# Layer-2 keys of rounds 2 and 3 turned by DMA instead of TensorE, in a four-layer gated cross-attention kernel

## The chip, the cores and the metric

One Trainium2 chip, all 8 cores, one program on each; each core works on one batch row and the cores exchange nothing. The metric is device time in microseconds (us) of the slowest core. Each core has five instruction queues: TensorE (PE in the profile; PEld are its weight loads), VectorE (DVE), ScalarE (ACT), GpSimd (POOL) and SyncE (SP), which here only issues DMAs. Each queue runs its instructions in order; between queues the program synchronises by semaphores written by hand.

## The reference, cut to what matters

Four layers run in sequence on a state `x` of 128 tokens by 256 per batch row; each adds a gated cross-attention and a gated feed-forward. The change touches what happens during layer 1's cross-attention (called C in the kernel) and what layer 2's cross-attention (E) needs. Layer 2 attends from the tokens of a row to the context of **all** eight rows, with quantised keys:

```python
kv = (cond @ Wkv + bkv).reshape(1, -1, 2, H, hd)
k, v = (kv[:, :, 0], kv[:, :, 1])
...
q = _fq_sym(q, axis=-1)
k = _fq_sym(k, axis=-1)      # per key and head: s = max|k|/127, round(k/s)*s
attn = jnp.einsum('bhqd,bhkd->bhqk', q, k)
```

`H` is 16 heads, `hd` is 16. The keys don't depend on `x`, so the kernel prepares them long before layer 2 starts. Layer 1's cross-attention, in the middle of which this falls, projects queries, keys and values in two sets (own tokens and context), normalises each head, does softmax attention on 8 groups of 4 head-columns, rounds to fp8 steps and multiplies by a weight `wproj` of 4096 by 256:

```python
cat = jnp.concatenate([core, xout], axis=-1)
catq = _div_clamp_fp8(cat, proj_smooth)
return jnp.einsum('bsi,oi->bso', catq, wproj) * (proj_in_scale * proj_w_scale)
```

## The kernel before, in words

The layers' halves are named A to H: A and B are layer 0, C and D layer 1, E and F layer 2, G and H layer 3. Each has one function per engine (`C_tensor`, `C_scalar`, ...), and each engine runs them in that order.

**Layer-2 keys.** The 1024 context tokens are 8 blocks of 128, taken two at a time in 4 rounds (0 to 3). Round r goes like this: TensorE projects keys and values of two blocks into two PSUM banks (`E_project`, line 1393); VectorE finds the quantisation step and the rounded keys (`E_keys`); GpSimd multiplies them back (`E_scaled_keys`, line 1468, flag `E_kts`). The float32 result is then split in three bf16 parts, high, middle and low, which are laid beside each other in the bf16 tile `E_kstack`, 128 tokens by 2 blocks of 1024 columns: ScalarE casts the high part (`E_high`, line 1435, recorded at line 1439), GpSimd subtracts (`E_rest_of_high`, recorded at line 1478), ScalarE casts the middle part (`E_middle`, recorded at line 1443), GpSimd subtracts once more and writes the low part (`E_low`, line 1483, flag `E_kstacks`). Then TensorE transposes 16 pieces of 128 by 128 into PSUM banks 7 and 6 (`E_turn_keys`, line 1431, flag `E_kturned`, one count per block), and ScalarE copies each bank to the tile `E_kT` (`E_keys_T`, line 1448, flag `E_kTs`). There is one `E_kstack`, so `E_high` of a round waits until the round before has been turned.

**Where the rounds stand.** Rounds 0 and 1 lie in layer 0's feed-forward and at the start of C. Round 2 is turned by TensorE just before C's slots, and copied out by ScalarE in slot 0; round 3 is turned in slot 3 (`last_keys` of `C_tensor`, line 902) and copied in slot 3 of `C_scalar` (line 976). GpSimd writes the low part of round 3 in its slot 2 (line 1009).

**Layer 1's slots.** C handles 8 units u of four 128-column groups each, written out by hand as slots (`C_slots`, line 799): in slot n each engine does its stages in the listed order, a stage with lag k for unit n - k. TensorE's list is `project_k`, `next_q`, `project_v`, `turn_k`, `scores` (lag 2), `weigh` (lag 4), `turn_p` (lag 3), `out_` (lag 6), `turn_q` (lag 1), then the layer-2 extras. `weigh(0)` writes PSUM bank 6 and `out_` bank 7, the two banks that the layer-2 keys went through, so `weigh(0)` waits for the copy of the last keys (`E_kTs` 8 of 8). `out_(0)` waits for the weight `C_proj`. VectorE's part of a slot is the statistics of each head (`head_variances`, line 732), the maximum of the scores (`largest`, line 1064), the rounding (`rounded`, lines 1075 to 1077 and 744 to 746) and, in the first slots, the scaled inputs (`scaled_input`, lines 1039 to 1046). ScalarE's are `normed_q` (line 941), `q_T` (line 958), `exps` (line 966), `p_T` (line 974).

**Loads.** SyncE sends all DMAs, in the order of lines 2033 to 2052. `C_proj`, 4 MB, lies in SBUF over `E_kstack` (the tile `back`), so it may be sent only when the last round has been turned:

```python
sp.wait_ge(x_done.sem, x_done.at(LB))
send("C_q")
send("D_small")
sp.wait_ge(E_kturned.sem, E_kturned.at(NB - 1))
send("C_proj")
```

Behind it wait the weights of layer 1's feed-forward (`D_attention`, `D_ffn`) and everything later.

Of the kernel before, what the change touches and what calls it, by code (L numbers as in the profile page):

```python
# [28 lines left out]
P = 128  # L29
NB = 8  # L30
# [55 lines left out]
def program(nc, t, out):  # L86
    with ExitStack() as ctx:
# [70 lines left out]

        loads = {}

        def group(name):
            loads[name] = [sem("in_" + name), []]

        def load(name, dst, src, columns=None):
            src = t[src]
# [639 lines left out]

        def C_tensor(pe):
            E_turn_keys(pe, 1)
            C_cross_values(pe, 0)
            turn_x(pe, LC, P_BANK)
            C_turn_k(pe, 0)  # L810
            E_project(pe, 3)

            def project_k(u):
                if u >= 2 and brings(u):
                    if u == 2:
                        loaded(pe, "C_k")
                        pe.wait_ge(C_scaled.sem, C_scaled.at(1))
                    pe.wait_ge(C_vdone.sem, C_vdone.at(brings(u) - 1))
                    C_project(pe, KV_BANK, 2, wC["k"], 512 * (brings(u) % 2)).then_inc(C_k.sem, 1)

            def project_q(u):
                if u == 0:
                    loaded(pe, "C_qx")
                    pe.wait_ge(C_scaled.sem, C_scaled.at(0))
                if u == 4:
                    loaded(pe, "C_q")
                    pe.wait_ge(C_scaled.sem, C_scaled.at(3))
                if u >= 2:
                    pe.wait_ge(C_qns.sem, C_qns.at(u - 2))
                C_project(pe, Q_BANK[u % 2], cross(u), wC["qx" if cross(u) else "q"], 1024 * quad(u) + 512 * (u % 2)).then_inc(C_q.sem, 1)  # L830

            def next_q(u):
                if u:
                    project_q(u)

            def project_v(u):
                if u >= 2 and brings(u):
                    if u == 2:
                        loaded(pe, "C_v")
                        pe.wait_ge(C_scaled.sem, C_scaled.at(2))  # L840
                    pe.wait_ge(C_kns.sem, C_kns.at(brings(u)))
                    C_project(pe, KV_BANK, 3, wC["v"], 512 * (brings(u) % 2)).then_inc(C_v.sem, 1)

            def turn_k(u):
                if brings(u):
                    pe.wait_ge(C_qTs.sem, C_qTs.at(u - 1))
                    C_turn_k(pe, brings(u))

            def turn_q(u):
                if u == 0 or brings(u):  # L850
                    pe.wait_ge(C_kTs.sem, C_kTs.at(brings(u) if u else 0))
                else:
                    pe.wait_ge(C_qTs.sem, C_qTs.at(u - 1))
                pe.wait_ge(C_qns.sem, C_qns.at(u))
                for h in range(4):
                    last = nc.tensor.transpose(PS[:, T_BANK, h * P:(h + 1) * P], C_[u % 2]["qn"][:, h, :], ident[:])
                last.then_inc(C_qturned.sem, 1)

            def scores(u):
                kT = C_kxT if cross(u) else C_kT  # L860
                pe.wait_ge(C_qTs.sem, C_qTs.at(u))
                if u:
                    pe.wait_ge(C_exp.sem, C_exp.at(u - 1))
                for h in range(4):
                    last = nc.tensor.matmul(PS[:, S_BANK, h * P:(h + 1) * P], C_[u % 2]["qT"][:, h, :],
                                            kT[:, 4 * quad(u) + 2 * (u % 2) + h // 2, :], start=True, stop=True)
                last.then_inc(C_scores.sem, 1)

            def turn_p(u):
                pe.wait_ge(C_ps.sem, C_ps.at(u))  # L870
                if u:
                    pe.wait_ge(C_pTs.sem, C_pTs.at(u - 1))
                else:
                    pe.wait_ge(C_kns.sem, C_kns.at(1))
                for h in range(4):
                    last = nc.tensor.transpose(PS[:, P_BANK, h * P:(h + 1) * P], C_[u % 2]["p"][:, h, :], ident[:])
                last.then_inc(C_pturned.sem, 1)

            def weigh(u):
                v = C_vx if cross(u) else C_vs  # L880
                pe.wait_ge(C_pTs.sem, C_pTs.at(u))
                pe.wait_ge(C_vdone.sem, C_vdone.at(pair(u)))
                if u == 0:

                    pe.wait_ge(E_kTs.sem, E_kTs.at(NB - 1))
                if u:
                    pe.wait_ge(C_oread.sem, C_oread.at(u - 1))
                for h in range(2):
                    last = nc.tensor.matmul(PS[:, O_BANK, h * D:(h + 1) * D], v[:, 4 * quad(u) + 2 * (u % 2) + h, :],
                                            flat(C_[u % 2]["pT"][:, 2 * h:2 * h + 2, :]), start=True, stop=True)  # L890
                last.then_inc(C_o.sem, 1)

            def out_(u):
                if u == 0:
                    loaded(pe, "C_proj")
                pe.wait_ge(C_cats.sem, C_cats.at(u))
                for h in range(4):
                    last = nc.tensor.matmul(PS[:, OUT_BANK, 0:D], C_[u % 2]["cat"][:, h, :], wC["proj"][:, 4 * block_of(u) + h, :],  # L898
                                            start=u == 0 and h == 0, stop=u == ROUNDS - 1 and h == 3)
                last.then_inc(C_out.sem if u == ROUNDS - 1 else C_outs.sem, 1)  # L900

            def last_keys(u):
                if u == 3:
                    E_turn_keys(pe, 3)

            def values(u):
                if u == 5:
                    E_turn_value_most(pe)
                if u == 6:
                    E_spread_values(pe)  # L910

            project_q(0)
            C_cross_keys(pe, 1)
            C_cross_values(pe, 1)
            E_turn_keys(pe, 2)
            C_slots([(0, project_k), (0, next_q), (1, project_v), (1, turn_k), (2, scores), (4, weigh), (3, turn_p), (6, out_), (1, turn_q),
                     (0, last_keys), (3, values)])

        C_outs = flag("C_outs", 8)

        def C_scalar(act, ch):
# [54 lines left out]
            def last_keys(u):  # L976
                if u == 0:
                    C_v_out(act, 1)
                    E_keys_T(act, 2)
                    E_high(act, 3)  # L980
                if u == 1:
                    E_middle(act, 3)
                if u == 3:
                    E_keys_T(act, 3)

            C_slots([(1, v_out), (1, k_T), (2, exps), (3, p_T), (1, q_T), (0, normed_q), (0, last_keys)])

# [341 lines left out]
        E_ROUNDS = NB // 2  # L1329
# [40 lines left out]
        E_kread, E_vread = flag("E_kread", 4), flag("E_vread", 4)  # L1370
        E_krounded = flag("E_krounded", 4)
        E_kts, E_khi, E_kus, E_kmid, E_kstacks = flag("E_kts", 4), flag("E_khi", 4), flag("E_kus", 4), flag("E_kmid", 4), flag("E_kstacks", 4)
        E_kturned, E_kTs = flag("E_kturned", 8), flag("E_kTs", 8)
        E_vmax, E_vall, E_vqs = flag("E_vmax", 4), flag("E_vall", 2), flag("E_vqs", 2)
        E_vturned, E_vdiagonal, E_vspread = flag("E_vturned"), flag("E_vdiagonal"), flag("E_vspread")
        E_top = follow(C_max, HE)
# [43 lines left out]

        def E_turn_keys(pe, r):
            pe.wait_ge(E_kstacks.sem, E_kstacks.at(r))
            if r < E_ROUNDS - 1:

                pe.wait_ge(E_kread.sem, E_kread.at(r + 1))
                pe.wait_ge(E_vread.sem, E_vread.at(r + 1))
            else:
                pe.wait_ge(E_kTs.sem, E_kTs.at(2 * r - 1))
            for b in range(2):
                for tt in range(TE):  # L1430
                    last = nc.tensor.transpose(PS[:, E_TB[b], :].bitcast(BF16)[:, tt * P:(tt + 1) * P],
                                               E_kstack[:, HE * b + 2 * tt:HE * b + 2 * tt + 2].rearrange("p a b c -> p (a b c)"), ident_b[:])
                last.then_inc(E_kturned.sem, 1)

        def E_high(act, r):
            act.wait_ge(E_kts.sem, E_kts.at(r))
            if r:
                act.wait_ge(E_kturned.sem, E_kturned.at(2 * r - 1))
            nc.scalar.copy(E_kstack[:, :, 0, :], heads(E_kt, 2 * HE)).then_inc(E_khi.sem, 1)

        def E_middle(act, r):
# [3 lines left out]
        def E_keys_T(act, r):  # L1445
            for b in range(2):
                act.wait_ge(E_kturned.sem, E_kturned.at(2 * r + b))
                nc.scalar.copy(E_kT[:, :, (2 * r + b) * P:(2 * r + b + 1) * P],
                               PS[:, E_TB[b], :].bitcast(BF16).rearrange("p (t k) -> p t k", t=TE)).then_inc(E_kTs.sem, 1)

        def E_clear(pool, ch):
            pool.wait_ge(x_done.sem, x_done.at(LD))
# [132 lines left out]
        def E_tensor(pe):  # L1585
# [10 lines left out]
                last = nc.tensor.transpose(PS[:, E_MISC, :].bitcast(BF16)[:, tt * P:(tt + 1) * P],  # L1596
                                           E_stack[:, 2 * tt:2 * tt + 2].rearrange("p a b c -> p (a b c)"), ident_b[:])
            last.then_inc(E_qturned.sem, 1)
            pe.wait_ge(E_kTs.sem, E_kTs.at(NB - 1))
            pe.wait_ge(E_qTs.sem, E_qTs.at())  # L1600
            pe.wait_ge(E_qTs_odd.sem, E_qTs_odd.at())

# [424 lines left out]
        def _(sp):  # L2027
# [8 lines left out]
            sp.wait_ge(x_done.sem, x_done.at(LB))  # L2036
            send("C_q")
            send("D_small")
            sp.wait_ge(E_kturned.sem, E_kturned.at(NB - 1))
            send("C_proj")  # L2040

            sp.wait_ge(C_q.sem, C_q.at(3))
# [176 lines left out]
```

## Time and profile before

| what | us |
| --- | --- |
| median of 3 runs | 280.71 |
| lowest and highest run | 279.33, 282.13 |
| the profiled execution | 281.31 |
| span of its slowest core (core 2), first to last instruction | 279.5 |
| spans of all cores | 272.2 to 279.5 |
| busy on core 2: PE, DVE, ACT, POOL | 214.5, 178.8, 139.7, 95.0 |

The span is a little shorter than the execution's own time, because it counts from the first to the last recorded instruction. Busy shares are means over the whole program; what a change in one stage is worth is read from that stage. Times inside the program below count from the start of the span of the core named.

### The profile page before, as it was taken

Reading aid. Unit: us, or ns where it says so; the run is one execution under the profiler, and the core shown is the slowest. Engines: PE = TensorE matmul, PEld = TensorE weight load, DVE = VectorE, ACT = ScalarE, POOL = GpSimd, SP = SyncE. Lnnn points to the kernel's source line nnn. Section 1 sums busy time; section 2 is a strip of 40 time slices with the busy share of each in tenths; the row PEclk is TensorE's granted clock in tenths of the full one; section 3 lists DMA queues with packets and bytes.
Section 4 is the critical chain, followed back from the end, with each engine's and each line's share of the span. In section 5 each row is a group of like instructions: output and inputs, shape, how many; then the busy total and the mean of one; then the engine's idle time right before and its main releaser. Section 6 shows DMA issues by size and latency. Waiting matters only on the chain.

```text
span 279.5 us, 4123 instructions; the slowest of 8 cores (272.2 to 279.5 us)
## 1 busy us (share of the span) xinstructions
PE 214.5 (77%) x1433; PEld 156.8 (56%) x1440; DVE 178.8 (64%) x478; ACT 139.7 (50%) x313; POOL 95.0 (34%) x138
## 2 busy tenths in 40 slices
PE   0748776968994999978678899883777648969696
PEld 0537554736552656657556888661344435844595
DVE  5416888997999776996794153137999923373012
ACT  1204688486186688666201157403799940614420
POOL 4050133304654444553432850014667711001100
PEclk9968979999999799999999799888599975995779
DMA  5998993005200079899200891000000000000000
GB/s 133 243 330 297 310 326 161 2 0 209 107 2 0 0 253 312 280 305 366 116 0 0 261 366 58 0 0 2 0 0 4 1 2 0 0 2 0 0 0 19
DMA packets 7669, 31.22 MB, mean 112 GB/s; under 512 B 1993, under 2 KB 3666, under 8 KB 5346
## 3 DMA queue, kind: packets, MB, share of 16 engines
q1 hardware_dynamic: 7650, 30.98, 33.9%
q8 instruction: 11, 0.18, 0.3%
q14 instruction: 8, 0.07, 0.1%
HBM read 30.84 MB, written 0.13 MB: 111 GB/s over the span
## 4 chain that ended last, share of the span: by engine, by line
PE 38%; DVE 36%; ACT 12%; issue 6%; DMA 5%; POOL 2%; SPq 1%; POOLq 0%; DVEq 0%; ACTq 0%
PE PS L240 16%; DVE small L1700 5%; DMA E_kv<-in_E_kv 5%; DVE C_stats L732 2%; ACT front L1268 2%; PE PS L1408 2%; PE PS L898 2%; PE PS L1947 2%; DVE front L1707 2%; PE PS L1244 2%; SPq L2031 1%; DVE front L1828 1%; DVE front L793 1%; DVE front L1075 1%; DVE front L746 1%
## 5 line engine op out<-in xcount | busy, mean ns | idle before, releaser
L240 PE MATMUL PS<-back,front 128*128 128x512 f32 (+1 forms) x52 | 26.0, 637 | 3.7 <-DVE front L793 3.0
L1408 PE MATMUL PS<-E_kv,ctxT 128*128 128x256 f32 x64 | 17.8, 427 | 6.6 <-DMA E_kv<-in_E_kv 5.9
L1650 ACT ACTIVATE front<-PS,small 128x1024 f32<-128x1024 f32 x16 | 19.2, 1203 | 2.8 <-POOL small L1670 2.5
L1700 DVE TENSOR_REDUCE small<-PS 128x1 f32<-128x1024 f32 x16 | 19.3, 1220 | 2.0 <-PE PS L1607 1.8
L966 ACT ACTIVATE front<-PS,C_top 128x128 f32<-128x128 f32 x32 | 11.3, 365 | 15.4 <-DVE C_top L1064 15.4
L1408 PEld LDWEIGHTS PS<-E_kv,ctxT 128*128 128x128 f32 x64 | 13.4, 217 | 9.6 <-issue 7.5
L740 POOL TENSOR_TENSOR C_rstd<-C_rstd,minus_half 128x4 f32<-128x4 f32 x12 | 12.4, 1032 | 15.4 <-DVE C_rstd L737 15.4
L240 PEld LDWEIGHTS PS<-back,front 128*128 128x128 f32 x52 | 10.1, 211 | 12.8 <-issue 11.5
L240 PE MATMUL PS<-front,back 128*128 128x128 f32 (+1 forms) x103 | 15.4, 313 | 1.3 <-ACT back L557 0.7
L898 PE MATMUL PS<-back,front 128*128 128x256 f32 x64 | 15.3, 382 | 1.2 <-POOL front L1025 1.2
L240 PEld LDWEIGHTS PS<-front,back 128*128 128x128 f32 (+1 forms) x104 | 13.8, 214 | 2.3 <-issue 0.8
L941 ACT ACTIVATE front<-PS,C_offset,C_rstd 128x128 f32<-128x128 f32 x32 | 12.2, 485 | 5.3 <-POOL C_offset L1007 5.3
L201 POOL TENSOR_TENSOR rstd<-moments,eps 128x1 f32<-128x1 f32 x4 | 0.8, 190 | 40.2 <-DVE moments L192 40.2
L224 ACT COPY xT<-PS 128x256 f32<-128x256 f32 x5 | 1.9, 372 | 24.8 <-PE PS L219 24.8
L1670 POOL TENSOR_SCALAR small<-small,ln 128x1 f32<-128x1 f32 x16 | 10.1, 632 | 10.9 <-DVE small L1700 10.8
L240 PEld LDWEIGHTS PS<-E_vq,front 128*128 128x128 bf16 x128 | 4.3, 97 | 16.6 <-ACT front L1644 15.5
L898 PEld LDWEIGHTS PS<-back,front 128*128 128x128 f32 x64 | 11.6, 190 | 3.3 <-POOL front L1025 2.0
L1607 PE MATMUL PS<-E_kT,front 128*128 128x512 bf16 x27 | 10.5, 478 | 3.2 <-ACT front L1638 1.6
L240 PE MATMUL PS<-E_vq,front 128*128 128x16 bf16 x128 | 5.8, 171 | 9.3 <-ACT front L1644 9.3
L1025 POOL TENSOR_TENSOR front<-front 128x512 f32<-128x512 f32 x8 | 9.6, 1204 | 9.4 <-DVE front L746 9.4
L1707 DVE TENSOR_SCALAR front<-front 128x1024 bf16<-128x1024 f32 x16 | 10.9, 686 | 1.5 <-ACT front L1650 1.5
L1018 POOL TENSOR_TENSOR front<-front,C_sum 128x512 f32<-128x512 f32 x8 | 8.3, 1039 | 9.9 <-DVE C_sum L1068 9.9
(360 smaller groups left out, 578.6 us busy)
## 6 DMA issues: line engine op xcount, KB each, us to landing
back<-in_C_proj SPq DMA_DIRECT2D x1, 4096.0 KB, 17.1
back<-in_C_qx SPq DMA_DIRECT2D x1, 2048.0 KB, 25.4
back<-in_C_q SPq DMA_DIRECT2D x1, 2048.0 KB, 9.5
back<-in_F_w SPq DMA_DIRECT2D x2, 1024.0 KB
front<-in_B_gate SPq DMA_DIRECT2D x1, 1024.0 KB, 15.7
front<-in_B_up SPq DMA_DIRECT2D x1, 1024.0 KB, 16.1
front<-in_B_down SPq DMA_DIRECT2D x1, 1024.0 KB, 17.7
back<-in_C_kx SPq DMA_DIRECT2D x1, 1024.0 KB, 17.5
```

The costliest lines, as they stand in the source:

```text
L240: last = nc.tensor.matmul(dst, a, b, start=n == 0, stop=n == len(pairs) - 1)
L740: return nc.gpsimd.tensor_tensor(C_rstd[:, n, :], C_rstd[:, n, :], minus_half[:, 0:4], ALU.pow)
L898: last = nc.tensor.matmul(PS[:, OUT_BANK, 0:D], C_[u % 2]["cat"][:, h, :], wC["proj"][:, 4 * block_of(u) + h, :], start=u == 0 and h == 0, ...
L941: last = nc.scalar.activation(C_[u % 2]["qn"][:, h, :], PS[:, Q_BANK[u % 2], h * P:(h + 1) * P], ACT.Identity, scale=C_rstd[:, 1 + u % 2, ...
L966: last = nc.scalar.activation(C_[u % 2]["p"][:, h, :], PS[:, S_BANK, h * P:(h + 1) * P], ACT.Exp, bias=C_top[:, u % 2, h:h + 1], accum_out ...
L1025: nc.gpsimd.tensor_tensor(c["cat"], c["t"], c["m"], ALU.subtract).then_inc(C_cats.sem, 1)
L1408: nc.tensor.matmul(PS[:, bank, b * D:(b + 1) * D], ctxT[:, 2 * r + b, k, :], wE_kv[:, k, half * D:(half + 1) * D], start=k == 0 and b == 0 ...
L1607: last = nc.tensor.matmul(PS[:, E_SCORES[u % 3] + n, :], E_qT[:, u % 2, u // 2, :], E_kT[:, u // 2, n * 512:(n + 1) * 512], start=True, st ...
L1650: nc.scalar.activation(E_e[:, u % 2], two(E_SCORES[u % 3]), ACT.Exp, scale=small[:, u:u + 1], bias=small[:, 48 + u:49 + u], accum_out=smal ...
L1670: nc.gpsimd.tensor_scalar(small[:, 48 + u:49 + u], small[:, 80 + u:81 + u], small[:, 32 + u:33 + u], ln_255[:], ALU.mult, ALU.add).then_in ...
L1700: nc.vector.tensor_reduce(small[:, 80 + u:81 + u], two(E_SCORES[u % 3]), AX.X, ALU.max).then_inc(E_top.sem, 1)
L1707: nc.vector.tensor_scalar(E_pb[:, u % 2], E_e[:, u % 2], MAGIC, MAGIC - 1.0, ALU.add, ALU.subtract).then_inc(E_pbs.sem, 1)
```

## The change

Rounds 0 and 1 stay as they are. For rounds 2 and 3 TensorE no longer transposes and ScalarE no longer copies; instead SyncE, once GpSimd has written the low part, issues two DMAs per round, each of which transposes one block of `E_kstack` (128 by 1024, bf16) straight into `E_kT` in SBUF. Their completion is counted on four existing load semaphores, whose first count (16) stands for the load and whose next (32) for the keys. `E_high` of round 3 on ScalarE now waits for round 2's two DMAs; `weigh(0)` waits only for rounds 0 and 1 to be out of PSUM; E's scores on TensorE wait for all four DMAs; and SyncE sends `C_proj` when all four have landed.

```diff
+        ALSO_KEYS = ["A_k", "A_q", "A_v", "E_bias"]
...
-            loads[name] = [sem("in_" + name), []]
+            loads[name] = [sem("in_" + name + ("_E_keys_landed" if name in ALSO_KEYS else "")), []]
...
                 if u == 0:
-                    pe.wait_ge(E_kTs.sem, E_kTs.at(NB - 1))
+                    pe.wait_ge(E_kTs.sem, E_kTs.at(3))
...
-            def last_keys(u):
-                if u == 3:
-                    E_turn_keys(pe, 3)
...
             C_cross_values(pe, 1)
-            E_turn_keys(pe, 2)
             C_slots([(0, project_k), (0, next_q), (1, project_v), (1, turn_k), (2, scores), (4, weigh), (3, turn_p), (6, out_), (1, turn_q),
-                     (0, last_keys), (3, values)])
+                     (3, values)])
...
                 if u == 0:
                     C_v_out(act, 1)
-                    E_keys_T(act, 2)
                     E_high(act, 3)
                 if u == 1:
                     E_middle(act, 3)
-                if u == 3:
-                    E_keys_T(act, 3)
...
+        E_keys_landed = [(loads[name][0], 16 * len(loads[name][1]) + 16) for name in ALSO_KEYS]
...
         def E_high(act, r):
             act.wait_ge(E_kts.sem, E_kts.at(r))
-            if r:
+            if 0 < r < 3:
                 act.wait_ge(E_kturned.sem, E_kturned.at(2 * r - 1))
+            if r == 3:
+                act.wait_ge(*E_keys_landed[0])
+                act.wait_ge(*E_keys_landed[1])
...
+        def E_turn_keys_by_dma(sp, r):
+            sp.wait_ge(E_kstacks.sem, E_kstacks.at(r))
+            for b in range(2):
+                keys = (2 * r + b) * P
+                sp.dma_start_transpose(E_kT[:, :, keys:keys + P], E_kstack[:, HE * b:HE * b + HE].rearrange("p a b c -> p (a b c)")).then_inc(
+                    E_keys_landed[2 * r - 4 + b][0], 16)
...
-            pe.wait_ge(E_kTs.sem, E_kTs.at(NB - 1))
+            for landed in E_keys_landed:
+                pe.wait_ge(*landed)
...
             send("D_small")
-            sp.wait_ge(E_kturned.sem, E_kturned.at(NB - 1))
+            E_turn_keys_by_dma(sp, 2)
+            E_turn_keys_by_dma(sp, 3)
+            sp.wait_ge(E_kturned.sem, E_kturned.at(3))
+            for landed in E_keys_landed:
+                sp.wait_ge(*landed)
             send("C_proj")
```

## Rows read from the trace of the kernel before

**Rows 1.** The cores of the profiled execution: span, mean granted TensorE clock.

```profile
core 2: 279.5 us, clock 0.902
```

**Rows 2.** Stretches of core 2: us, busy by engine (instructions), clock, DMA share, GB/s.

```profile
73.00:87.00 14.00, 12.81 (x59) 7.19 (x58) 13.31 (x57) 8.97 (x16) 7.13 (x10) 1.00 0.01 2
87.00:97.00 10.00, 7.04 (x33) 4.12 (x32) 9.06 (x39) 5.21 (x17) 5.74 (x8) 0.83 0.00 0
115.00:126.00 11.00, 8.92 (x48) 6.71 (x46) 10.69 (x32) 6.63 (x25) 6.57 (x10) 1.00 0.99 309
```

**Rows 3.** The chain that ended last, core 2: start, us, what.

```profile
100.77 1.82 ACT E_kT L1448 x2
102.73 1.10 PE PS L889 x4
```

**Rows 4.** TensorE's timeline, core 2: start, us, line, operation, idle before and releaser.

```profile
83.43 1.06 PE L865 MATMUL PS<-C_cross_kv,front 128*128 128x128 f32 x8
91.02 3.60 PE L240 MATMUL PS<-back,front 128*128 128x512 f32 x4 [2.96 <-DVE front L793]
...
96.67 1.06 PE L1431 MATMUL PS<-ident_b,back 128*128 128x128 bf16 x16
97.56 3.65 PE L240 MATMUL PS<-back,front 128*128 128x512 f32 x8
101.05 1.05 PE L865 MATMUL PS<-C_cross_kv,front 128*128 128x128 f32 x8
...
115.24 1.89 PE L898 MATMUL PS<-back,front 128*128 128x256 f32 x8
...
117.41 1.88 PE L240 MATMUL PS<-back,front 128*128 128x512 f32 x4
```

**Rows 5.** VectorE's timeline, core 2, in the same form.

```profile
88.92 0.69 DVE L1064 TENSOR_REDUCE C_top<-PS 128x4 f32<-128x512 f32 x1
...
99.53 0.89 DVE L732 BATCH_NORM_STATS2 C_stats<-PS 128x6 f32<-128x128 f32 x4 [1.10 <-PE PS L240]
...
109.51 0.69 DVE L1064 TENSOR_REDUCE C_top<-PS 128x4 f32<-128x512 f32 x1 [0.22 <-PE PS L865]
...
121.24 0.88 DVE L732 BATCH_NORM_STATS2 C_stats<-PS 128x6 f32<-128x128 f32 x4
```

**Rows 6.** ScalarE's timeline, core 2, in the same form.

```profile
79.21 1.95 ACT L1448 COPY E_kT<-PS 128x1024 bf16<-128x1024 bf16 x2
81.01 0.67 ACT L1439 CAST back<-back 128x512 bf16<-128x512 f32 x1
81.53 0.83 ACT L958 ACTIVATE front<-PS,C_col 128x512 f32<-128x512 f32 x1
...
100.61 1.98 ACT L1448 COPY E_kT<-PS 128x1024 bf16<-128x1024 bf16 x2
```

**Rows 7.** GpSimd's timeline, core 2: the low parts of rounds 2 and 3.

```profile
72.71 1.16 POOL L1483 TENSOR_TENSOR back<-back 128x512 bf16<-128x512 f32 x1 [0.73 <-ACT back L1443]
...
90.56 1.15 POOL L1483 TENSOR_TENSOR back<-back 128x512 bf16<-128x512 f32 x1
```

**Rows 8.** SyncE's timeline, core 2: when the weight is issued.

```profile
97.75 0.33 SPq L2031 DMA_DIRECT2D back<-in_C_proj  x1
```

**Rows 9.** DMA issues, core 2: count, KB each, us from issue to landing.

```profile
back<-in_C_proj SPq DMA_DIRECT2D x1, 4096.0 KB, 17.1
out<-X SPq DMA_DIRECT2D x1, 128.0 KB, 1.7
```

**Rows 10.** What line 898 (`out_`) waited for on core 0: us, times.

```profile
  DMA back<-in_C_proj: 0.2, 1
```

**Rows 11.** SP's DMA queue, core 2 (72 to 75; 0 to 3.5; whole): packets, MB, share.

```profile
q1 hardware_dynamic: 82, 0.04, 4.7%
...
q1 hardware_dynamic: 285, 0.26, 29.0%
...
q1 hardware_dynamic: 7650, 30.98, 33.9%
```

More of the change, by code:

```diff
@@ L1372, in program @@
         E_kts, E_khi, E_kus, E_kmid, E_kstacks = flag("E_kts", 4), flag("E_khi", 4), flag("E_kus", 4), flag("E_kmid", 4), flag("E_kstacks", 4)
-        E_kturned, E_kTs = flag("E_kturned", 8), flag("E_kTs", 8)
+        E_kturned, E_kTs = flag("E_kturned", 4), flag("E_kTs", 4)
+        E_keys_landed = [(loads[name][0], 16 * len(loads[name][1]) + 16) for name in ALSO_KEYS]
         E_vmax, E_vall, E_vqs = flag("E_vmax", 4), flag("E_vall", 2), flag("E_vqs", 2)
@@ L1422, in E_turn_keys @@
             pe.wait_ge(E_kstacks.sem, E_kstacks.at(r))
[L1423 to L1428, printed above, removed]
+            pe.wait_ge(E_kread.sem, E_kread.at(r + 1))
+            pe.wait_ge(E_vread.sem, E_vread.at(r + 1))
             for b in range(2):
```

## The prediction, made before the change was run

> **What bounds the kernel now.** I first read the list of cores: core 2 sets the time with a span of 279.5 us [rows 1], and the profiled execution took 281.31 us, 0.6 above the median of 280.71. Only the stretch from round 2's low part to the end of layer 1's slots is touched, so the next view is the busy time by stretch [rows 2]. The reader should see that VectorE is full: 13.31 of 14.00 us, 9.06 of 10.00, and later 10.69 of 11.00. Until 97 us what TensorE or ScalarE saves therefore buys next to nothing. The chain that ended last shows the one place where the keys themselves bind [rows 3]: ScalarE's two copies of round 3 take 1.82 us of it and release `weigh(0)` on TensorE (line 889). The timelines then give each engine's order and what its idle time waited for.
>
> **What is removed.** Two bursts of 16 transposes and two pairs of copies.
> - *Round 3 on TensorE:* the burst is 1.06 us long and the next projection starts 0.89 us after it began [rows 4]. That projection feeds VectorE's statistics at 99.53 us, which waited 1.10 us for it [rows 5], so VectorE moves forward by 0.89 us.
> - *Round 3 on ScalarE:* the copies take 1.98 us [rows 6]. Without them `weigh(0)` can follow the scores of unit 2, which began at 101.05, lasted 1.05 and now begin 0.89 earlier: 101.2 in place of 102.73, so TensorE gains 1.5 us.
> - *What follows:* the maximum at 109.51 us waited 0.22 us for TensorE [rows 5]. VectorE can now be there 0.89 + 0.22 = 1.1 us earlier and TensorE 1.5; the smaller holds, **1.1 us**. From there VectorE is the full engine and carries it on.
> - *Round 2:* the same burst and a pair of copies of 1.95 us [rows 6], booked at nothing. What hides them is VectorE's work up to 97 us; were VectorE not full, up to 0.9 + 1.95 us would be there to gain.
>
> **What is added.** Four transposing DMAs, two to a round. No row shows one, so I bound X, the time from the low part's end until both have landed. The start-up and completion of a DMA is at most the 1.7 us of the output's store [rows 9]. For the data I assume pieces of one row of a 128-column block, 256 bytes: 2 x 1024 pieces on 16 engines are 128 to an engine. The queue's rows give the time of a packet as share x stretch x 16 / packets [rows 11]: 4.7% of 3 us gives 27.5 ns (0.5 KB each), 29.0% of 3.5 us gives 57 ns (0.9 KB), 33.9% of the whole span gives 198 ns (4 KB). So X is 1.7 + 3.5 = 5.2, 1.7 + 7.3 = 9.0 or 1.7 + 25.4 = 27.1 us. The floor is half a megabyte at the rate of the weight, 4 MB in 17.1 us: 2.1 + 1.7 = 3.8 us. I take **5.2 us**, as its packets are nearest to 256 bytes in size, and keep 3.8 and 27.1.
>
> Against the DMA stands the price of what it replaces: 16 blocks cost 1.06 us of TensorE and 1.98 us of ScalarE, 0.19 us a block [rows 4, 6]. The Trainium skill, VectorE: DVE Perf Modes, section "The three transpose paths", goes further against this change: it gives a 128 by 128 bf16 block 390 ns on TensorE and 1309 ns by DMA. The trace has TensorE's half of that cheaper, and no run here shows the other half yet; taken block by block the rule would make a round 16 x 1.309 = 20.9 us as an estimate, and the sum +26 us in place of -1.1.
>
> **The new waits.**
> - *`E_high` of round 3 on ScalarE* waits for round 2's DMAs. The low part ends at 72.71 + 1.16 = 73.9 us [rows 7], so they land at 79.1. `E_high` stood at 81.01 behind the copies that began at 79.21 [rows 6]; without them it comes at 79.2, so it waits for nothing. Queued behind it are `q_T(0)` and with it TensorE's scores at 83.43 [rows 4], then `normed_q(1)`, `E_middle` and the first exponentials; GpSimd's next subtraction waits for it too. With 0.67 us for itself and 0.83 for `q_T(0)` [rows 6] it may start at 81.9, X = 8.0, before those scores are late.
> - *`C_proj` on SyncE* goes when round 3's DMAs have landed, in place of right behind TensorE's burst: 90.56 + 1.15 = 91.7 us [rows 7] + 5.2 = 96.9, where it was 97.75 [rows 8]. Its 17.1 us [rows 9] put it down at 114.0, formerly 114.85. `out_(0)` stood at 115.24 [rows 4] and is now wanted at 114.1. That is just in time, as it was: on core 0 `out_` already waited 0.2 us for it [rows 10]. Behind `C_proj` on SyncE stand only the feed-forward's weights, which nobody needs before layer 1's slots are over. `C_q` and the small loads are issued ahead of the transposes; from 73 to 87 us the DMA share is 0.01 [rows 2], so the first pair finds an empty queue.
> - *TensorE's four waits ahead of layer 2's scores* cost nothing; the keys have landed a whole feed-forward earlier.
>
> **Sum.** -1.1 us: 281.3 becomes 280.2 for the profiled execution and 280.7 becomes **279.6 us** for the median.
>
> **How much room there is.** If `C_proj` lands late, TensorE stands at `out_(0)`, and behind it `turn_q(5)` and the projection at 117.41, which ends at 119.29 and is read by VectorE at 121.24 [rows 4, 5]. So 1.95 us of standing is covered: the whole gain stays up to X = 5.3 + 1.95 = 7.25 us, and the change breaks even 1.1 us later, at X = 8.35. Near there a second price starts: at 91.02 us TensorE came back from 2.96 us of idleness and four matmuls took 3.60 us, against 1.88 for four like them at 117.41 [rows 4]; the granted clock of that stretch is 0.83, where its neighbours show 1.00 [rows 2], so part of it ran at 1.2 in place of 2.4 GHz. A stand of 3 us may so cost 1.7 us more.
>
> **Rivals.**
> 1. *The weight comes late, slower.* The mechanism is the wait just described; X decides, from 8.35 us. With 57 ns a packet X is 9.0, and with both DMAs of a round one behind the other, each with its own start-up, 10.7. Then the change costs X - 8.35 + 1.7 = 2.4 to 4.1 us: 283.1 to 284.8 us, middle 284. For it: `C_proj` has no room today on cores 0 and 2. Against it: the queue is empty and no HBM is involved. Chance 0.30, two thirds of it above +2.8 us.
> 2. *Transposes cost many times a copy, much slower.* At 198 ns a packet X is 27.1. Round 2 lands at 101.0; ScalarE stands at `E_high`, and scores end at 101.0 + 0.67 + 0.83 (`q_T`) + 1.06 = 103.5 [rows 4, 6] in place of the 88.92 at which VectorE wants them [rows 5]: 14.6 us. Round 3 then begins at 106.3 and the weight lands at 106.3 + 27.1 + 17.1 = 150.5 against 129.8 wanted, another 20.7 - 1.95 + 1.7. In all +35, 316 us. By X = 20.9 + 1.7 the same steps give 10.1 + 15.9 = +26, 307 us; that is the skill's rule above. Against it: the other two packet rows. Chance 0.07.
> 3. *Hidden anyway.* X lies between 7.25 and 8.35, or VectorE, full from 115 to 126 us, closes its small gaps and gives the 1.1 us back. 280.7 us, chance 0.13.
>
> The forecast keeps 0.50. That the change doesn't do what it says I leave out: each removed instruction is gone from its queue.
>
> **How the numbers follow.** The range starts at the forecast less the 1.4 us by which a run lies below the median, 278.2, and reaches to rival 1's top plus as much, 286.2. It leaves out rival 2 (0.07) and about 0.09 at the edges; ends of X up to 10.7 are in it, 27.1 isn't. This kernel's measurement tells about 1% (2.8 us) from no change. Faster by more needs 1.7 us beyond the sum, which only scatter gives: 0.05. Slower is two thirds of rival 1 and rival 2: 0.27. Within: 0.68.
>
> **What would show it.** Line 1431 with 32 matmuls in place of 64 and line 1448 with 4 copies in place of 8; the transposes' time from issue to landing near 3 to 5 us; `C_proj` issued near 97 us; line 898 not waiting, or under 2 us, for the DMA of `C_proj`; `weigh(0)` near 101 us; line 1439's last instance not waiting for a DMA. A weight issued after 100 us, a long wait at line 898 and half the clock behind it would be rival 1; ScalarE standing at line 1439 for 10 us or more would be rival 2. The prediction is wrong if X exceeds 8.35 us, or if the 1.1 us is seen at 109 us and gone at the end of C.

## The result, and the profile after

The changed kernel takes 283.1 us in the median of 19 runs, the kernel before 280.35 in the median of 19 runs: a ratio of 1.0078, interval 1.0049 to 1.0107. The ratio leaves out the runs in which one half of the chip ran at a lower clock, and the medians keep them, so that their quotient of 1.0098 is a little higher. It is slower by 0.8%, where the prediction had it 1.1 us faster. The profiled execution took 282.24 us.

The cores again first, the slowest being core 2 as before [rows 1]:

```profile
core 2: 280.4 us, clock 0.884
```

Its span is 0.9 us longer, and its mean granted clock went from 0.902 to 0.884. Next the steps that the prediction named, beside [rows 8, 9]: SyncE's timeline on core 2 (start, us, what), and then its DMA issues (count, KB each, us from issue to landing):

```profile
91.73 2.61 SPq L1450 DMA_TRANSPOSE E_kT<-back  x2
96.25 0.34 SPq L2034 DMA_DIRECT2D back<-in_C_proj  x1
```

```profile
back<-in_C_proj SPq DMA_DIRECT2D x1, 4096.0 KB, 17.6
E_kT<-back SPq DMA_TRANSPOSE x4, 3.2
```

The transposing DMAs of round 3 are issued at 91.73 us, and 4.5 us later both have landed and the weight goes out, 1.5 us earlier than before. In TensorE's timeline on core 2 (start, us, line, operation, idle before and releaser) the saved time is there, and then it is gone:

```profile
101.01 1.03 PE L891 MATMUL PS<-front,C_cross_kv 128*128 128x256 f32 x4
...
114.00 1.89 PE L900 MATMUL PS<-back,front 128*128 128x256 f32 x8
...
122.45 0.60 PE L858 MATMUL PS<-ident,front 128*128 128x128 f32 x4
125.15 1.34 PE L867 MATMUL PS<-front 128*128 128x128 f32 x8 [2.10 <-ACT front L955]
126.28 1.92 PE L891 MATMUL PS<-front 128*128 128x256 f32 x4
127.99 1.06 PE L878 MATMUL PS<-ident,front 128*128 128x128 f32 x4
128.84 2.17 PE L900 MATMUL PS<-back,front 128*128 128x256 f32 x8
...
139.63 2.04 PE L891 MATMUL PS<-front 128*128 128x256 f32 x4 [2.07 <-DVE front L1069]
```

`weigh(0)` begins at 101.01 (102.73 before [rows 3]), `out_(0)` at 114.00 and without a wait (115.24 before [rows 4]): 1.24 us ahead. Then TensorE stands 2.10 us ahead of `scores(6)` (line 867), and what follows takes nearly twice its usual time: `weigh` 1.92 us instead of 1.03, four transposes 1.06 instead of 0.60. The same again behind a second stand of 2.07 us ahead of `weigh(6)`. The same rows of the kernel before, core 2 and then core 0 (lines are two or so lower there):

```profile
126.14 1.16 PE L865 MATMUL PS<-front 128*128 128x128 f32 x8 [2.09 <-ACT front L958]
127.13 1.03 PE L889 MATMUL PS<-front 128*128 128x256 f32 x4
...
138.94 1.10 PE L889 MATMUL PS<-front 128*128 128x256 f32 x4 [2.07 <-DVE front L1075]
...
126.45 2.03 PE L865 MATMUL PS<-front 128*128 128x128 f32 x8 [2.10 <-ACT front L958]
128.27 1.86 PE L889 MATMUL PS<-front 128*128 128x256 f32 x4
```

Both stands were there before, equally long; behind both core 2 ran at full speed, while core 0 ran at half behind the first. The stretch from 126 to 152 us of core 2 (us, busy by engine, clock, DMA share, GB/s), before and then after:

```profile
126.00:152.00 26.00, 20.39 (x108) 16.70 (x109) 18.30 (x39) 6.80 (x25) 8.74 (x8) 1.00 0.34 127
```

```profile
126.00:152.00 26.00, 21.97 (x96) 17.82 (x95) 16.82 (x35) 5.83 (x22) 8.24 (x7) 0.87 0.28 106
```

TensorE is busier with fewer matmuls, at a granted clock of 0.87 instead of 1.00: part of it at 1.2 GHz in place of 2.4. I call it a fall where `weigh`, 1.03 to 1.10 us at full speed, takes 1.17 us or more behind a stand. With C the time from the end of VectorE's addition that closes B to the end of the one that closes C (line 227; on core 2 of the kernel before 64.37 and 151.92 us), the eight cores of the two profiled executions read:

| kernel | C by core, us | falls at the first, second stand |
| --- | --- | --- |
| before | 89.9 89.7 87.5 87.6 89.7 87.5 87.5 89.8 | 4, 1 |
| after | 88.1 88.1 88.1 89.0 88.8 88.1 88.7 88.2 | 8, 6 |

Before, a core with a fall at the first stand needs 2.2 us more for C than one without. After, every core falls. A long C is not by itself a late end, though. From the end of B to VectorE's last addition the four cores that fell at the first stand before took 210.7 to 211.6 us, cores 2, 3 and 5, which did not fall, 212.8 to 213.0, and core 6 210.4: behind C the four needed only 121.0 to 121.8 us, cores 2, 3 and 5 125.4. After, seven of the eight that fell needed 125.4 to 126.3 us behind C, and only core 5 121.9.

### The profile page after: what moved, and what is told of

It is laid out like the page before. It is cut to its first block, busy times and chain, and to the rows that moved or that the text cites. A ratio compares the mean times of both kernels' runs of the same rounds, so it can differ in the third digit from the quotient of the medians.

```text
span 280.4 us, 4061 instructions; the slowest of 8 cores (274.5 to 280.4 us)
## 1 busy us (share of the span) xinstructions
PE 215.6 (77%) x1401; PEld 158.0 (56%) x1408; DVE 178.8 (64%) x478; ACT 136.3 (49%) x309; POOL 95.0 (34%) x138
## 2 busy tenths in 40 slices
DMA packets 11893, 32.27 MB, mean 115 GB/s; under 512 B 6217, under 2 KB 7890, under 8 KB 9570
## 4 chain that ended last, share of the span: by engine, by line
PE 39%; DVE 37%; ACT 10%; issue 6%; DMA 4%; POOL 2%; SPq 1%; POOLq 0%; DVEq 0%; ACTq 0%
PE PS L242 15%; DVE small L1703 5%; DMA E_kv<-in_E_kv 4%; PE PS L1403 3%; DVE C_stats L734 3%; ACT front L1262 2%; PE PS L900 2%; PE PS L1950 2%; DVE front L1710 2%; PE PS L1238 2%; DVE front L748 1%; DVE front L1069 1%; SPq L2034 1%; DVE front L1831 1%; DVE C_moments L737 1%
## 5 line engine op out<-in xcount | busy, mean ns | idle before, releaser
L242 PE MATMUL PS<-back,front 128*128 128x512 f32 (+1 forms) x52 | 25.3, 622 | 3.7 <-DVE front L795 3.0
L742 POOL TENSOR_TENSOR C_rstd<-C_rstd,minus_half 128x4 f32<-128x4 f32 x12 | 12.4, 1034 | 14.4 <-DVE C_rstd L739 14.4
L900 PE MATMUL PS<-back,front 128*128 128x256 f32 x64 | 16.0, 394 | 0.9 <-POOL front L1019 0.9
```

The lines of the kernel that those rows point to most:

```text
L242: last = nc.tensor.matmul(dst, a, b, start=n == 0, stop=n == len(pairs) - 1)
L742: return nc.gpsimd.tensor_tensor(C_rstd[:, n, :], C_rstd[:, n, :], minus_half[:, 0:4], ALU.pow)
```

## Experiments

Three theories. **A**: the removed TensorE and ScalarE work had kept TensorE's clock up, and half the clock behind the two stands is the loss. **B**: the DMAs disturb other transfers or engines (the page has 6217 packets under 512 bytes where it had 1993). **C**: half the clock is the loss, but which stand makes it fall depends on when the stand comes, so any shift moves it. Each run is compared with runs of the kernel before in its own sitting; their medians were 280.46 to 280.70 us.

**Bursts back.** Sixteen idle transposes at each of the two old places on TensorE, the rest as after.

```diff
+            idle_turns()   # ahead of the slots
...
+            def last_keys(u):
+                if u == 3:
+                    idle_turns()
```

> The changed kernel with TensorE's two bursts of 16 transposes put back where they stood, on the identity instead of the keys and read by nobody; the keys still come by DMA and ScalarE copies nothing. Theory A (the clock): the saving of 1.1 us is there at 114 us, but TensorE, with 32 transposes less and ahead of ScalarE, stands still more, its granted clock falls in the last third of layer 1's slots, and that costs more than was saved. Then with the bursts back the slots take 87.5 us or less from the end of layer 0 to the end of the slots (changed kernel 88.1 to 89.0), the granted clock from 126 to 152 us is back near 0.97 (changed kernel 0.92 over the cores), and the time is 279.5 to 280.5 us, ratio to the kernel before 0.997 to 1.001. Theory B (the DMAs: the transposes or the weight sent 1.5 us earlier disturb other transfers): nothing of this, ratio 1.006 to 1.010. Theory C (the shift: what stands where in time decides where the clock falls, not how much TensorE does): the bursts put TensorE back by 0.9 us, ratio 1.000 to 1.006, clock of 126 to 152 us in between.

Measured: 281.25 us, 1.0033 (1.0000 to 1.0065). Work was added, and about half of the loss went; 5 and 2 cores fall. The DMAs are all still there, and the interval only just reaches the 1.006 at which B begins; A missed by a little, C fits.

**Copies back.** ScalarE's four copies at their old places, from `E_kT` into a tile not yet in use, `weigh(0)` waiting for them.

```diff
+                    idle_copies(0)   # slot 0, ahead of E_high
...
+                if u == 3:
+                    idle_copies(2)
```

> The changed kernel with ScalarE's four copies put back where they stood, from keys of round 0 into a tile that is free by then, and weigh of unit 0 waiting for the last of them; TensorE's bursts stay away. Theory A: most of the saving of 1.1 us at 109 to 114 us is gone (it came from weigh of unit 0 no longer waiting), TensorE is idle even more, ratio 1.006 to 1.014. Theory B: like the changed kernel without ScalarE's share of the gain, 1.008 to 1.012. Theory C: TensorE's late waits stand where they stood before, so the clock falls as before and the ratio is 0.998 to 1.003.

Measured: 280.96 us, 1.0020 (0.9988 to 1.0052); 3 and 2 cores fall. So TensorE's own bursts are not needed for it: A, at 1.006 to 1.014, missed, B missed too, and C held.

**Both stands filled.** Four idle matmuls ahead of `scores(6)` and of `weigh(6)`, in the kernel after and in the kernel before.

```diff
+                if u == 6:
+                    keep_clock(Q_BANK[0], 4)   # in scores, and in weigh
```

> The changed kernel with four matmuls that nobody reads (128 by 256, float32, about 0.43 us each) put on TensorE ahead of the scores of unit 6 and four ahead of weigh of unit 6, where it stood idle for 2.10 and 2.07 us, into a PSUM bank that is free by then. Theory A: the granted clock from 126 to 152 us returns to 0.98 to 1.00 on every core, the stretch from the end of layer 0 to the end of layer 1's slots takes 86.4 to 87.0 us, ratio to the kernel before 0.990 to 0.997. Theory B: no change against the changed kernel, ratio 1.006 to 1.010. Theory C: the clock falls elsewhere, ratio 1.000 to 1.006.

> The kernel before with the same eight matmuls at the same two places. Theory A: the cores that took 89.7 to 89.9 us for that stretch go to 87.5 like the others, ratio 0.993 to 0.998, and the changed kernel with the matmuls is 0.8 to 1.5 us faster than this one, which would be the DMA's own worth with the clock held. Theory B: no gain here, ratio 0.999 to 1.002, and the changed kernel with the matmuls slower than this one by 2 to 3 us. Theory C: ratio 0.998 to 1.004.

Measured: 279.22 us, 0.9951 (0.9922 to 0.9979) with the change; 280.24 us, 1.0005 (0.9975 to 1.0036) without. The transposing DMAs are all there in the first of them, so B is out. No core falls in either; C is 86.5 to 87.0 us with the change and 87.5 to 88.0 without. So the change's own worth in C is 1.0 us, once the clock is held. For the kernel before, A's gain did not come: its cores with the long C got shorter ones, but the next stage (from VectorE's addition 3.4 us behind C to the end of layer 1's feed-forward) took 31.0 to 31.4 us on all eight, where the four with the long C had had 29.7.

**Which stand.** The kernel after once more, with the first fill alone, and with the second alone, in one sitting.

> The kernel after, unchanged, in the same sitting as its two variants below. If the loss belongs to the kernel: ratio 1.005 to 1.011 again, mean granted clock of the cores near 0.896 where the kernel before has 0.910. If it belonged to the sitting: ratio 0.999 to 1.004 and a mean clock of 0.905 or more, and then what the bursts and copies put back seemed to recover is open again.

> The kernel after with the first fill alone: four idle matmuls ahead of scores(6), where TensorE stood 2.10 us at 123 us. Theory A (half the clock behind an idle gap is what is lost): with the gap of 2.07 us ahead of weigh(6) left, the fall comes there instead, and C keeps part of the loss: C 87.2 to 88.0 us (86.6 with both fills, 88.1 to 89.0 with none), ratio 0.997 to 1.004. Rival (the first fall decides all that follows): C 86.6, ratio 0.992 to 0.998.

> The kernel after with the second fill alone: four idle matmuls ahead of weigh(6). The first gap stays and the matmuls behind it run at half the clock. Theory A: C 87.2 to 88.3 us, ratio 0.999 to 1.007, so that the two fills of the earlier run share its gain. Rival (only the last gap matters, as its fall lasts into the next stage): C 86.6 to 87.0, ratio 0.992 to 0.998.

Measured: 282.46 us, 1.0071 (1.0043 to 1.0100), 7 and 7 cores falling, so the loss belongs to the kernel; 279.07 us, 0.9935 (0.9910 to 0.9960); and 282.38 us, 1.0043 (1.0017 to 1.0070), 6 and 0 cores. The first stand alone decides, as far as the runs tell it; A's even split missed, the rival held. TensorE on core 4 with the first fill (line 234 is the fill):

```profile
123.20 1.89 PE L234 MATMUL PS<-had 128*128 128x256 f32 x8
125.46 1.16 PE L870 MATMUL PS<-front 128*128 128x128 f32 x8 [0.37 <-ACT front L958]
126.46 1.03 PE L894 MATMUL PS<-front 128*128 128x256 f32 x4
...
138.26 1.10 PE L894 MATMUL PS<-front 128*128 128x256 f32 x4 [2.07 <-DVE front L1072]
```

The second stand is as long as ever, 2.07 us, and with nothing fallen at the first this core runs on at full speed; three others fall there, but `weigh` takes only 1.17 to 1.32 us, at most 0.3 longer. C is 86.4 to 87.0 us.

**All gaps filled**, up to the start of layer 1's feed-forward, in both kernels (two matmuls ahead of `weigh(7)`, one ahead of `out_(7)`, one behind the transposes of the feed-forward's input).

> The kernel after with the two fills of the run above (four idle matmuls ahead of scores(6) and of weigh(6)) and three more later: two ahead of weigh(7), one ahead of out_(7), one behind the transposes of layer 1's feed-forward, where TensorE idles 1.19, 0.77 and 0.72 us. With the first two fills alone C took 86.6 us, but the stretch behind it took 31.3 us on five of eight cores and 29.7 on three, its projection 5.3 or 3.8 us. Theory A (the lost microsecond is lost to half the clock, wherever an idle gap puts it): 29.7 on all cores, C still 86.6 to 87.0, about 277.7 us, ratio 0.987 to 0.993. Theory C (the fall only moves on to the next gap): the next stage pays, 279 us again, ratio 0.993 to 0.998.

> The kernel before with the same five fills. Theory A, with the clock held in C and behind it what is left between this kernel and the one above is the change's own worth: 0.9 to 1.0 us slower than the one above, C 87.5 to 88.0 us against 86.6 to 87.0, about 278.7 us, ratio 0.990 to 0.996. Rival (the transposes by DMA bring nothing by themselves, the first pair of fills fell well by chance): within 0.3 us of the run above.

Measured: 278.99 us, 0.9949 (0.9917 to 0.9980), and 279.55 us, 0.9960 (0.9923 to 0.9996). C is 86.3 to 87.1 against 87.4 to 88.0, the change's 1 us again. In the kernel after the later fills bought nothing more, and A's 277.7 us missed: the stage behind C still took 31.3 us on five cores of eight, as it did in the kernel before. There the other three took 28.0 us, less than any core without these fills, so they may have bought something; 0.9960 and the 1.0005 of two fills have overlapping intervals. Over the whole program the two intervals overlap, so the 0.6 us between them is not told apart from none.

**Twice the DMA**, with both stands filled: each pair issued again when it has landed.

```diff
+            for b in range(2):
+                sp.wait_ge(*E_keys_landed[2 * r - 4 + b])
+            for b in range(2):
+                sp.dma_start_transpose(...)   # the same again
```

> The kernel after with the first two fills, and every pair of transposing DMAs issued twice, the second pair when the first has landed (the same data again). X, the time from the low part's end until the keys may be used, goes from 4.5 to about 8 us. The prediction's working: C_proj is issued 3.5 us later and lands at about 117.5, out_(0) stands 3.5 us, 1.95 of it covered, so C is 1.0 to 1.6 us longer than with the fills alone (87.6 to 88.2 against 86.6), up to 1.7 more where the clock falls behind the stand; 280.5 to 282 us, ratio 0.999 to 1.006. Rival 1 of the prediction taken at its word (break-even at X = 8.35): no slower than the kernel before. Rival (the weight has slack that the trace does not show): C 86.6, ratio 0.993 to 0.997. E_high of round 3 waits until about 82, at the edge of its room.

Measured: 286.39 us, 1.0193 (1.0143 to 1.0243), outside every case. SyncE and TensorE on core 1:

```profile
89.58 2.58 SPq L1455 DMA_TRANSPOSE E_kT<-back  x2
94.15 2.57 SPq L1462 DMA_TRANSPOSE E_kT<-back  x2
98.71 0.34 SPq L2046 DMA_DIRECT2D back<-in_C_proj  x1
```

```profile
115.81 3.78 PE L905 MATMUL PS<-back,front 128*128 128x256 f32 x8 [4.08 <-DMA back<-in_C_proj]
...
120.23 2.53 PE L242 MATMUL PS<-back,front 128*128 128x512 f32 x4
```

X is 9.1 us, not 8. `out_(0)` stands 4.08 us and then takes 1.89 us more than at full clock, the projection 0.65 more. With the 1.95 us of cover that the prediction counted, 4.08 + 1.89 + 0.65 - 1.95 = 4.7, and C of this core is 91.2 us against 86.5 with the fills alone. Rival 1's mechanism is real, half the clock behind the stand included (granted clock 0.50 on this core from 116 to 120 us); it showed at an X 4.6 us longer than the change has. Cores 0, 2, 4 and 6 stood 0.6 to 1.9 us only (below).

**Round 2 alone by DMA**, round 3 as before, both stands filled.

> The kernel after with the first two fills, but round 3 turned by TensorE and copied by ScalarE as before; only round 2 goes by DMA. The prediction books round 2 at nothing and all of the gain at round 3: C 87.5 us as in the kernel before with the same fills (against 86.6 with both rounds by DMA), about 280.2 us, ratio 0.997 to 1.001. Rival (VectorE is not the cover, round 2's burst and copies cost as well): C 87.0 or less, ratio 0.994 to 0.997.

Measured: 280.89 us, 1.0013 (0.9982 to 1.0044), C 87.4 to 88.2 as in the kernel before with the fills. Round 2 is worth nothing, as booked; round 3 carries all of the 1 us.

**What makes the clock fall.** First the two small stands that are new since TensorE runs ahead, 0.57 us ahead of `scores(4)` and 0.37 ahead of `scores(5)`, were filled with one matmul each.

> The kernel after with one idle matmul (0.47 us) ahead of scores(4) and one ahead of scores(5), where TensorE, now early, stands 0.57 and 0.37 us for ScalarE; the kernel before had no such stand there. The two gaps of 2.10 and 2.07 us later are left as they are. History theory (the small stands are what makes the clock fall at the big gaps): falls at the first gap on at most 5 of 8 cores and at the second on at most 3, as in the kernel before (4 and 1), ratio 0.995 to 1.004. Otherwise (the small stands don't matter, something else in the stretch before does): 7 or 8 cores fall at the first gap, ratio 1.005 to 1.010.

Measured: 282.47 us, 1.0084 (1.0045 to 1.0122), 8 and 5 cores fall: the small stands don't matter. Then it showed in the timelines that from the end of TensorE's stand of 2.95 us at 88 us to the end of the one at 123 us there are 35.0 to 35.2 us in the kernel before and in both kernels with work put back, and 34.0 to 34.2 us in the kernel after, in its repetition, in the second fill alone and in the run with the small stands filled, on every core. Below they are called 35.1 and 34.1. A pause on VectorE, between the two stands and ahead of both:

```diff
+            def pause(u):
+                if u == 3:   # 1 in the other kernel
+                    ch.link(nc.vector.memset(E_vsteps[:], 0.0))
+                    ch.link(nc.vector.memset(E_vsteps[:], 0.0))
```

> The kernel after with 1.0 us of idle work on VectorE (two memsets of 128x512, 0.485 us each) at the head of slot 3, that is between TensorE's stand of 2.95 us at 88 us and its stand of 2.10 us at 123 us; nothing else is put back. Spacing theory: the distance from the end of the first stand to the end of the second goes from 34.1 to 35.1 us, as in the kernel before and in the two that put bursts or copies back, and then the clock falls behind the second stand on 3 to 5 of 8 cores instead of 7 or 8; C is 87.5 us without a fall and 89.8 with one; ratio 1.000 to 1.005, so faster than the kernel after although work was added. Theory of the work (TensorE's or ScalarE's own instructions in the stretch before are what keep the clock): 7 or 8 cores fall, C about 89.1, ratio 1.008 to 1.014.

> The kernel after with the same 1.0 us of idle work on VectorE at the head of slot 1, ahead of both stands. Spacing theory: the distance stays 34.1 us, 6 to 8 cores fall at the second stand, C about 89.1 us (88.1 and the pause), ratio 1.008 to 1.014. If the mere pause or a later place in time were what decided, as in the run above: 3 to 5 cores, ratio 1.000 to 1.005.

Measured: 281.31 us, 1.0021 (0.9993 to 1.0050), distance 35.1 to 35.2 us, 5 and 1 cores fall, C 87.5 or 89.1 to 89.7. With an idle microsecond on the full engine most of the loss is gone, by the medians; the interval reaches up to 1.0050, that of the repetition of the kernel after down to 1.0043. The work put back is not needed for it, so the theory of the work, at 1.008 to 1.014 and 7 or 8 cores, is out. The other: 282.54 us, 1.0048 (1.0011 to 1.0085), distance 33.8 to 34.2, but 2 and 5 cores fall where 6 to 8 were expected at the first. So the distance alone doesn't decide. The timeline shows the other half: how the clock fell behind the stand at 88 us. Core 0 and then core 2 of the kernel before [rows 4 has the first of core 2]:

```profile
91.29 2.66 PE L240 MATMUL PS<-back,front 128*128 128x512 f32 x4 [2.96 <-DVE front L793]
93.75 1.06 PE L766 MATMUL PS<-ident,front 128*128 128x128 f32 x4
94.60 1.64 PE L865 MATMUL PS<-C_cross_kv,front 128*128 128x128 f32 x8
...
94.46 0.60 PE L766 MATMUL PS<-ident,front 128*128 128x128 f32 x4
94.90 1.06 PE L865 MATMUL PS<-C_cross_kv,front 128*128 128x128 f32 x8
```

On core 0 the projection behind that stand is partly at full speed and the next two operations at half; on core 2 the projection is slow throughout (3.60) and the next ones are not. With 35.1 us between the stands this sorts the cores of the kernel before and of the pause between the stands without exception: all 9 that go like core 0 fall at 123 us, none of the 7 that go like core 2. With the bursts back the 5 that fall go like core 0, but so do two that don't; with the copies back the 3 that fall, and again two that don't. With 34.1 us (after, its repetition, the second fill alone and the small stands filled) all 24 that go like core 0 fall, and 5 of the 8 that go like core 2. The pause ahead of both made six cores go like core 2, of which two fell, and two cores did not fall behind the first stand at all. That is read off, not isolated by a run.

## Why the prediction was wrong

**What held.** X was taken as 5.2 us and was 4.5; the weight was to go at 96.9 and went at 96.25, and its wait at line 900 is not there on any core. `weigh(0)` was to come at 101.2 and came at 101.01. `E_high` came at 79.31 (79.2), waiting for no DMA. The gain was put at 1.1 us: 1.24 at `out_(0)`, and 1.0 in C with the clock held. Round 2 was nothing. The price of a DMA in the Trainium skill, VectorE: DVE Perf Modes, section "The three transpose paths", 1309 ns per 128 by 128 block, does not hold for this use taken block by block: 16 blocks landed in 4.5 us, 0.28 us each. Rival 2 fell with that.

**The step that failed** is the last of the sum: "From there VectorE is the full engine and carries it on." It was read from busy shares, and the clock was in the working only as a price of a late weight. The microsecond gained brings TensorE to the stand at 123 us 1 us sooner after the stand at 88, and there its clock falls on 7 or 8 cores where it fell on 4. That the loss hangs on this stand is shown by filling it alone, 0.9935 against 1.0071; why the clock falls there more often stays open beyond what the pauses show. Without a fall C went from 87.5 to 86.5 us; with it, to 88.1 to 89.0.

Averaged over the cores C is 88.4 us after and 88.6 before: of the gain of 1.0 us, 0.8 is paid back in the same slots. The loss itself lies behind C: from the end of B to VectorE's last addition the cores take 213.7 us on average in the profiled execution and 212.8 in the repetition, against 211.6 before, 1.5 to 2.3 us of it behind C. The granted clock shows it over the runs as well: its mean over the cores is 0.909 to 0.913 for the kernel before, 0.896 and 0.897 after, 0.906 with the first stand filled, 0.911 with both. That one fill took 3.4 us off the median; by core it is 1.7 us in C and 0.8 us behind it on average, and no core then needs more than 124.2 us behind C, where the repetition has up to 126.3. So at least a part of what is lost behind C hangs on the fall in C too. How early the fall comes goes with it: of 17 cores that fell with 35.1 us between the stands (before, bursts back, copies back, pause between the stands) 16 needed 121.0 to 122.0 us behind C and one 125.4; of 23 that fell with 34.1 (after, its repetition, small stands filled) 17 needed 125.4 to 126.3. That is read off as well; through which waits it comes, one profiled execution per kernel does not settle.

The prediction had named one sign that came up, the 1.1 us gone at the end of C. That 283.1 us lies in its range of 278.2 to 286.2 is luck: that part of the range was there for a late weight, and the weight was early.

**What could have been seen.** The rows were core 2's, and it was one of the four that did not fall; they stopped at 126 us, where its fall would have begun. C by core in the kernel before, 87.5 on four and 89.7 to 89.9 on four, shows that one and the same stage already ran at either clock. The Trainium skill, TensorE: Matmul & The Clock Gate, section "Part 1: The HAM clock gate", says that the gate's monitor runs free of the kernel, so that how much runs slow varies between runs of the same kernel. The trace agrees: one program, stands of 2.09 to 2.10 us on all cores, `weigh` behind them 1.03 us on four and 1.80 to 1.91 on four. The rivals priced a late weight, dearer transposes and a hidden gain; none was an early TensorE with a slower clock.

## What to carry to other kernels

Before a gain is carried to the end, look on every core at what follows each stand of TensorE of some 2 us: where some cores run at half the clock behind it and some don't, a shift of 1 us can cost more than it saves. Fill such a stand with a few idle matmuls and measure again; here four of them on an idle bank turned +0.7% into -0.65%, and that version beats both kernels. It need not pay: fills at both stands of the kernel before removed every fall there and bought nothing (1.0005). A transposing DMA inside SBUF is a fair trade for TensorE and ScalarE work on the critical path, as long as what queues behind it has the time of its landing to spare.

## What was not expected of the hardware

To issue a pair of transposing DMAs took SyncE's queue 2.6 to 2.7 us in most cases, a plain load of 4 MB 0.34 (others showed more, `D_v` 1.84). The 4 MB of `C_proj` landed after 12.4 to 18.7 us, by core, and mostly one core of each neighbouring pair (0 and 1, 2 and 3, and so on) has the short time: with the DMAs doubled 13.7 to 14.9 us on the even cores and 16.6 to 17.7 on the odd ones, which is why only the odd ones stood long. The Trainium skill, DMA: Bandwidth & Descriptors, section "Where 436 GB/s comes from", gives two cores one memory stack of 716 GB/s, about 358 each; the trace has 4 MB in 12.4 us, 338 GB/s, at best and 224 at worst, both under that share. That sharing makes the two times is not tested here.
